# Layer 0 of a CIN kernel's first chunk built by selecting matmuls, the squares split from the loaded field tile, field rows stored two chunks ahead, and no dummy matmuls

### What is the reference?

```python
def _cin_layer(h, x0, W, b):                     # h: (B,H,D), x0: (B,32,D)
    z = jnp.einsum('bhd,bmd->bhmd', h, x0).reshape(bsz, H * M, d)
    return jax.nn.relu(jnp.einsum('bcd,oc->bod', z, W) + b[None, :, None])
...
e = stack of tbl_f[ids[:, f]], f = 0..31         # (B, 32, 64)
out0 = _cin_layer(e, e, W0, b0)                  # 128 outputs
next_hidden, direct0 = out0[:, :64], out0[:, 64:]
direct1 = _cin_layer(next_hidden, e, W1, b1)     # 64*32 products
z = sum over D of concatenate([direct0, direct1])
h = concatenate([z, dense_ctx]); relu(h@W_top1+b), relu(..@W_top2+b), ..@W_top3
```

### What was edited?

- Chunk 0 no longer goes through DRAM for layer 0. VectorE spreads the gathered rows over 512 columns (`spaced`, four operations), five float32 matmuls with 0/1 matrices make x4 and the four rotations in PSUM, VectorE multiplies them tile by tile, and the squares of chunk 0 come from `spaced_sq` in one float32 matmul.
- From chunk 1 on, the squares are taken from the loaded x4 tile: ScalarE writes the rounded square (sq_hi) and, on the partitions whose index modulo 4 is 2 or 3, the full square into PSUM; VectorE makes sq_t from both. The DRAM tensor sq_rows, its stores and its loads, and the six stages are gone. TensorE's squares matmul comes after the low part of the chunk before it.
- The rows of chunk t+1 are stored before the loads of chunk t; the first three chunks are stored ahead of the loop. The layer-1 weights are loaded in four parts, after the first loads of fields. The low part of the weights is made by GpSimd.
- Layer 1's first two groups of chunk 0 are not split but multiplied in float32. In chunk 0, TensorE does group 0, then layer 0 of chunk 1, then group 1 and the rest, and then the spreading matmuls of chunk 1.
- GpSimd issues no gather during chunk 0. WARM is (0, 0, 0): no dummy matmul is left.

```diff
 SPLIT = 3
 NZ, NH, NL = 4, 3, 3
 XB, RB = 3, 2
+AHEAD = 2
 FIRST_GATHERS = 16
-STAGES = [(0, 1), (1, 2), (2, 4), (4, 8), (8, 12), (12, 16)]
-STAGE_AT = {0: 2, 1: 3, 4: 4, 8: 5}
-WARM = (46, 6)
+WARM = (0, 0, 0)
 
 
 def parts(t, k):
 
-    return 0 if (t, k) == (T - 1, HT - 1) else SPLIT
-
-
-GROUPS = [("L0", 0, 0)]
-for _t in range(T):
+    return 0 if (t, k) in ((0, 0), (0, 1), (T - 1, HT - 1)) else SPLIT
+
+
+
+GROUPS = [("L0", 0, 0), ("L1", 0, 0), ("L0", 1, 0)] + [("L1", 0, k) for k in range(1, HT)]
+for _t in range(1, T):
     if _t + 1 < T:
         GROUPS.append(("L0", _t + 1, 0))
     GROUPS += [("L1", _t, k) for k in range(HT)]
...
@@ -228,45 +239,51 @@
 
         @block.sync
         def _(sp):
-            sp.dma_start(ids_sb[:, :, :], ids.rearrange("n p f -> p n f")).then_inc(ids_loaded, 16)
-            sp.dma_start(c0[:, :], pack0).then_inc(pack0_loaded, 16)
-            sp.dma_start(w0_parts, pack_w0).then_inc(w0_loaded, 16)
-            sp.dma_start(w1_t[:, :, :, :].rearrange("p j k o -> p (j k o)"), w1).then_inc(w1_loaded, 16)
-
-            for t in range(T):
+            def store_rows(t):
                 sp.wait_ge(gathered[t], 16 * IPC)
                 mine = emb[:, t * IPC:(t + 1) * IPC, :].rearrange("p i d -> p (i d)")
                 for copy in range(2):
                     sp.dma_start(x_rows[t, copy * F:(copy + 1) * F, :].rearrange("f (g c) -> (f g) c", g=G),
-                                 mine).then_inc(x_stored, 16)
-                sp.wait_ge(x_stored, 32 * (t + 1))
+                                 mine).then_inc(x_stored[t % (AHEAD + 1)], 16)
+
+            def load_pairs(t):
+                sp.wait_ge(x_stored[t % (AHEAD + 1)], 32 * (t // (AHEAD + 1) + 1))
+                if t > RB:
+                    sp.wait_ge(sq_masked, t - RB)
                 if t >= RB:
-                    sp.wait_ge(x4_ready, t - RB + 1)
+                    sp.wait_ge(z_ready, at0(t - RB) + 1)
                 sp.dma_start(x4[:, t % RB, :], rows_of(t, 0, [[C, F], [0, P // F], [1, C]])
                              ).then_inc(x4_loaded[t % RB], 16)
-                if t >= RB:
-                    sp.wait_ge(z_ready, at0(t - RB) + 1)
                 for a in range(L0_TILES):
                     sp.dma_start(rot[:, t % RB, a, :], rows_of(t, 4 * a + 1, [[C, F], [C, 4], [1, C]])
                                  ).then_inc(rot_loaded[t % RB], 16)
-                stage = [n for n, (t0, t1) in enumerate(STAGES) if t0 <= t < t1][0]
-                sp.wait_ge(sq_low, stage + 1)
-                for part, src in enumerate((sq_hi, sq_lo)):
-                    sp.dma_start(sq_rows[t, part].rearrange("f (g c) -> (f g) c", g=G),
-                                 src[:, gather_cols(t, t + 1)].bitcast(F32)).then_inc(sq_stored, 16)
+
+            def load_fields(t):
+                sp.wait_ge(x_stored[t % (AHEAD + 1)], 32 * (t // (AHEAD + 1) + 1))
                 if t >= XB:
                     sp.wait_ge(z_ready, at1(t - XB, HT - 1) + 1)
                 for j in range(XT):
                     sp.dma_start(x_t[:, t % XB, j, :], rows_of(t, MT * j, [[0, RT], [C, MT], [1, C]])
                                  ).then_inc(x_loaded[t % XB], 16)
-                sp.wait_ge(sq_stored, 32 * (t + 1))
-                if t >= RB:
-                    sp.wait_ge(out0_ready, t - RB + 1)
-                for part in range(2):
-                    sp.dma_start(sq_t[part * H:(part + 1) * H, t % RB, :].bitcast(F32),
-                                 bass.AP(sq_rows.tensor, (t * 2 + part) * F * C, [[C, F], [0, 2], [1, C]])
-                                 ).then_inc(sq_loaded[t % RB], 16)
-                if t == 2:
+
+            sp.dma_start(ids_sb[:, :, :], ids.rearrange("n p f -> p n f")).then_inc(ids_loaded, 16)
+            sp.dma_start(cr[:, :], pack_r).then_inc(pack_r_loaded, 16)
+            sp.dma_start(w0_parts, pack_w0).then_inc(w0_loaded, 16)
+            store_rows(0)
+            sp.dma_start(c0[:, :], pack0).then_inc(pack0_loaded, 16)
+            load_fields(0)
+            store_rows(1)
+            load_pairs(1)
+            store_rows(2)
+            for k in range(HT):
+                sp.dma_start(w1_t[:, k, :, :].rearrange("p j o -> p (j o)"), w1[k]).then_inc(w1_loaded[k], 16)
+            load_fields(1)
+            for t in range(2, T):
+                if t + 1 < T:
+                    store_rows(t + 1)
+                load_pairs(t)
+                load_fields(t)
+                if t == 3:
                     sp.dma_start(top[:, :], pack_top).then_inc(top_loaded, 16)
                     sp.dma_start(feat_a[0:H, :], dense).then_inc(top_loaded, 16)
 
@@ -297,33 +314,36 @@
             for i in range(FIRST_GATHERS):
                 gather(i)
             done = FIRST_GATHERS
+            for k in range(HT):
+                pool.wait_ge(w1_high, k + 1)
+                pool.tensor_tensor(w1_lo[:, k, :, :], w1_t[:, k, 0:SPLIT, :], w1_hi[:, k, :, :],
+                                   ALU.subtract).then_inc(w1_split, 1)
             for t in range(T):
                 for k in range(HT):
                     if parts(t, k):
                         low_part(t, k)
-                    if k % 2 and done < BC // G:
...
-            def square(stage):
-                t0, t1 = STAGES[stage]
-                for t in range(t0, t1):
-                    act.wait_ge(gathered[t], 16 * IPC)
-                if stage >= 1:
-                    act.wait_ge(sq_low, stage)
-                cols = slice(0, (t1 - t0) * GC)
-                rows = emb[:, t0 * IPC:t1 * IPC, :].rearrange("p i d -> p (i d)")
-                nc.scalar.activation(sqf[:, cols], rows, ACT.Square).then_inc(squared, 1)
-                act.wait_ge(squared, stage + 1)
-                nc.scalar.copy(sq_hi[:, gather_cols(t0, t1)], sqf[:, cols]).then_inc(sq_high, 1)
+            def square_high(t):
+                act.wait_ge(x4_loaded[t % RB], 16 * ((t + RB - 1) // RB))
+                if t > RB:
+                    act.wait_ge(sq_ready, t - RB)
+                nc.scalar.activation(sq_hi[:, t % RB, :], x4[:, t % RB, :], ACT.Square).then_inc(sq_high, 1)
+
+            def square_masked(t):
+                act.wait_ge(z_ready, at0(t) + 1)
+                nc.scalar.activation(p_x4[:, :], x4[:, t % RB, :], ACT.Square, scale=low_row).then_inc(sq_masked, 1)
 
             def copy_x4(t):
-                act.wait_ge(x4_loaded[t % RB], 16 * (t // RB + 1))
-                if t >= 1:
-                    act.wait_ge(z_ready, at0(t - 1) + 1)
+                act.wait_ge(x4_loaded[t % RB], 16 * ((t + RB - 1) // RB))
...
@@ -354,29 +374,39 @@
                     act.wait_ge(high_used, h - NH + 1)
                 nc.scalar.copy(z_hi[:, h % NH, :, :], z[:, n % NZ, 0:SPLIT, :]).then_inc(zh_ready, 1)
 
+            act.wait_ge(x4_built, 1)
+            nc.scalar.copy(x4[:, 0, :], p_x4[:, :]).then_inc(x4_copied, 1)
+            act.wait_ge(spaced_ready, G)
+            nc.scalar.activation(spaced_sq[:, :], spaced[:, :], ACT.Square).then_inc(spaced_squared, 1)
             act.wait_ge(pack0_loaded, 16)
             nc.scalar.copy(sq_w_hi[:, :], w0_sq).then_inc(sq_w_high, 1)
-            square(0)
-            act.wait_ge(w1_loaded, 16)
-            nc.scalar.copy(w1_hi[:, :, :, :], w1_t[:, 0:SPLIT, :, :]).then_inc(w1_high, 1)
-            square(1)
-            copy_x4(0)
-            copy_x4(1)
             relu_out0(0)
             hidden_high(0)
-            for t in range(T):
+            copy_x4(1)
+            square_high(1)
+            for k in range(HT):
+                act.wait_ge(w1_loaded[k], 16)
+                nc.scalar.copy(w1_hi[:, k, :, :], w1_t[:, k, 0:SPLIT, :]).then_inc(w1_high, 1)
+            square_masked(1)
+            high_part(0, 2)
+            relu_out0(1)
+            hidden_high(1)
+            high_part(0, 3)
+            copy_x4(2)
+            square_high(2)
+            for t in range(1, T):
+                if t + 1 < T:
+                    square_masked(t + 1)
                 high_part(t, 0)
+                high_part(t, 1)
                 if t + 2 < T:
                     copy_x4(t + 2)
-                high_part(t, 1)
-                if t in STAGE_AT:
-                    square(STAGE_AT[t])
+                    square_high(t + 2)
                 high_part(t, 2)
                 if t + 1 < T:
                     relu_out0(t + 1)
                     hidden_high(t + 1)
-                if t >= 1:
...
@@ -394,13 +424,6 @@
         @block.vector
         def _(dve):
 
-            def square_low(stage):
-                t0, t1 = STAGES[stage]
-                dve.wait_ge(sq_high, stage + 1)
-                cols = gather_cols(t0, t1)
-                nc.vector.tensor_tensor(sq_lo[:, cols], sqf[:, 0:(t1 - t0) * GC], sq_hi[:, cols],
-                                        ALU.subtract).then_inc(sq_low, 1)
-
             def z_free(n):
                 if n >= NZ:
```

(153 more changed lines are left out.)

25 lines of the change are left out of this document (18 added, 7 removed).

### What does the profiler show before the change?

How to read it: one execution, slowest core, us unless ns; L and a number is a source line. 1 busy time by engine, 2 the same in 40 slices (tenths; PEclk the granted TensorE clock), 3 DMA queues, 4 the chain that set the end, 5 groups by cost and what they waited for, 6 DMA issues and landing times.

```text
span 346.4 us, 3911 instructions; the slowest of 8 cores (332.3 to 346.4 us)
## 1 busy us (share of the span) xinstructions
PE 313.4 (90%) x1005; PEld 204.7 (59%) x1005; DVE 229.2 (66%) x138; ACT 139.9 (40%) x149; POOL 250.3 (72%) x100
## 2 busy tenths in 40 slices
PE   2929393994999999999999999999999999999997
PEld 1814152653657576666667576666575766666766
DVE  1210649628958486877768486899696968776900
ACT  1201044135444433553533442574645354453503
POOL 4760066846797969678978966769979798888850
PEclk9976786786688888888888889999999999999999
DMA  7597966586967655267666566567577673000000
GB/s 176 130 246 149 264 154 145 171 201 195 244 156 222 170 167 172 75 168 165 164 176 155 127 169 169 133 165 203 168 168 183 159 210 103 2 0 1 0 2 0
DMA packets 34487, 50.47 MB, mean 146 GB/s; under 512 B 4705, under 2 KB 12962, under 8 KB 34210
## 3 DMA queue, kind: packets, MB, share of 16 engines
q1 hardware_dynamic: 33442, 49.17, 54.7%
q0 software_dynamic: 1024, 1.05, 2.1%
HBM read 46.01 MB, written 4.19 MB: 145 GB/s over the span
## 4 chain that ended last, share of the span: by engine, by line
PE 73%; DMA 8%; issue 7%; SPq 7%; DVE 3%; ACT 2%; ACTq 0%; DVEq 0%
PE p_out L520 24%; PE p_out L511 16%; PE p_out L491 14%; PE p_out L530 12%; PE hid L502 4%; DMA x_rows<-emb 4%; DMA x<-x_rows 2%; DMA sq_rows<-sq_lo 2%; SPq L260 1%; SPq L250 1%; DVE z L425 1%; SPq L266 1%; DVE sq_lo L401 1%; ACT z_hi L355 1%; PE p_out L494 1%
## 5 line engine op out<-in xcount | busy, mean ns | idle before, releaser
L294 POOL TENSOR_TENSOR z_lo<-z,z_hi 128x1536 fp32r<-128x1536 f32 x63 | 218.1, 3481 | 72.6 <-ACT z_hi L355 53.0
L425 DVE TENSOR_TENSOR z<-x_t,hid 128x2048 f32<-128x2048 f32 x64 | 143.6, 2282 | 43.3 <-PE p_out L491 36.2
L355 ACT CAST z_hi<-z 128x1536 fp32r<-128x1536 f32 x63 | 93.0, 1477 | 130.2 <-DVE z L425 118.0
L520 PE MATMUL p_out<-z_hi,w_hi 128*128 128x512 f32 x189 | 107.6, 569 | 0.0
L520 PE MATMUL p_out<-z_hi,w_lo 128*128 128x512 f32 x189 | 78.9, 418 | 0.0
L491 PE MATMUL p_out<-z,w_t 128*128 128x512 f32 x128 | 68.0, 682 | 11.7 <-DVE z L415 11.7
L511 PE MATMUL p_out<-z,w_t 128*128 128x512 f32 x134 | 75.5, 651 | 0.0
L530 PE MATMUL p_out<-z_lo,w_hi 128*128 128x512 f32 x189 | 57.8, 416 | 0.0
L491 PEld LDWEIGHTS p_out<-z,w_t 128*128 128x128 f32 x128 | 27.8, 219 | 42.4 <-issue 41.1
L520 PEld LDWEIGHTS p_out<-z_hi,w_hi 128*128 128x128 f32 x189 | 39.1, 207 | 23.2 <-issue 17.5
L520 PEld LDWEIGHTS p_out<-z_hi,w_lo 128*128 128x128 f32 x189 | 39.0, 206 | 23.1 <-issue 17.5
(11 more groups left out here) (37 smaller groups left out, 99.5 us busy)
## 6 DMA issues: line engine op xcount, KB each, us to landing
rot<-x_rows SPq DMA_DIRECT2D x64, 256.0 KB
x_t<-x_rows SPq DMA_DIRECT2D x64, 256.0 KB
x<-x_rows SPq DMA_DIRECT2D x16, 256.0 KB
sq_t<-sq_rows SPq DMA_DIRECT2D x32, 128.0 KB
x_rows<-emb SPq DMA_DIRECT2D x32, 64.0 KB
top<-pack_top SPq DMA_DIRECT2D x1, 1028.0 KB
w_t<-w SPq DMA_DIRECT2D x1, 1024.0 KB
sq_rows<-sq_hi SPq DMA_DIRECT2D x16, 64.0 KB
```

Source lines behind the costliest of these rows:

```text
L294: pool.tensor_tensor(z_lo[:, h % NL, :, :], z[:, n % NZ, 0:SPLIT, :], z_hi[:, h % NH, :, :], ALU.subtract).then_inc(zl_ready, 1)
L355: nc.scalar.copy(z_hi[:, h % NH, :, :], z[:, n % NZ, 0:SPLIT, :]).then_inc(zh_ready, 1)
L425: nc.vector.tensor_tensor(z[:, n % NZ, :, :], x_t[:, t % XB, :, :], hid[k][:, :].unsqueeze(1).to_broadcast([P, XT, C]), ALU.mult).then_inc ...
L520: last = nc.tensor.matmul(p_out1[t % 2][:, :], w[:, j, k, :], z_hi[:, h % NH, j, :], start=False, stop=False)
```

### How long did it take before?

| | before |
|---|---|
| time, median of 3 | 349.72 us (347.9 to 351.38) |
| the profiled execution: its time / span of its slowest core (core 0) | 348.02 us / 346.4 us |
| spans of the other cores | 332.3 us (core 2), 332.4 (core 3), 343.3 to 346.0 (the rest) |
| mean granted TensorE clock | 0.875 on core 0, 0.949 on core 2 |
| busy: TensorE / GpSimd / VectorE / ScalarE | 313.4 / 250.3 / 229.2 / 139.9 us |
| DMA | 50.47 MB, mean 146 GB/s |

### What was expected?

TensorE was taken to bound the kernel once fed. The sum was 349.7 - 12 (start) - 10 (stages) - 6 (DRAM waits) + 1 (fallen clock) = 323 us; predicted 322 us, range 303 to 333.

### Faster or slower?

The kernel now needs 6.1% less time.

| | before | changed |
|---|---|---|
| time, median (lowest to highest) | 350.55 us (347.9 to 352.15) | 328.15 us (326.1 to 331.52) |
| ratio, 95% interval | | 0.939 (0.919 to 0.959) |
| the profiled execution: its time / span of its slowest core | 348.02 / 346.4 us | 326.1 / 324.5 us (core 1) |
| busy on that core: TensorE / GpSimd / VectorE / ScalarE | 313.4 / 250.3 / 229.2 / 139.9 us | 301.2 / 246.4 / 224.7 / 150.5 us |
| DMA | 50.47 MB | 43.19 MB |

On a held core TensorE's granted clock was 0.81 for a stretch, in the profiles 140 to 160 us long; on a core at full clock it was 1.00 from about 65 us on, apart from a few us at the lower of its two levels behind most times that TensorE had stood idle.

The account below looks back on a forecast made before the run.

Parts of the forecast that it names:

- 10 us on these stages: Squares' stages in chunks 0, 1, 4 and 8: 12 us of TensorE idle time and half clock, less 2 for new squares.
- 12 us on the earlier start of chunk 0: Kernel start: first group of layer 1 at 28 to 30 us instead of chunk 1's layer 0 at 41.67; 12 us gained.
- the first group of layer 1 at 28 to 30 us: Chunk 0 on TensorE: layer 1 was to begin at 28 to 30 us, from gathered rows at about 11.6 us.
- The ten new matmuls: Start of chunk 0: five selecting, four of layer 0 and one for squares, float32, 512 columns, estimated at 11 to 13 us.
- fewer waits on the DRAM trip: Early chunks: fewer waits for data going through DRAM, 6 us gained.
- The clock was forecast to stay at 0.81 on the slowest core: TensorE's granted clock, 0.81 from 140 to 200 us before, was to stay, paying back part of the idle time won.
- full clock throughout: Whole kernel with TensorE never held at the lower granted clock: about 304 us.
- its slower case: Without the dense start the clock stays at 0.81 to the end: 317 + 28 + 9, 354 us; slower given 0.02.
- The forecast that the dummies save nothing: Dummy matmuls at the start lie in a wait, so taking them out saves nothing by itself.
- The fallen clock in the first matmuls: First matmuls of the kernel run at a fallen clock, 1 us added to the time.

### Why the time fell by 22 us, and why the prediction's total was right and two of its terms were not

**The main cause is the squares' stages.** Before, ScalarE squared and rounded the gathered rows of several chunks at once, and VectorE subtracted, in the middle of chunks 0, 1, 4 and 8. The spans of single cores are compared here, those at full clock and those whose clock was held at 0.81 for a long stretch each with their like. With only the new squares put into the kernel before, core spans fell from 333.2 to 307.45 us at full clock and from 347.25 to 330.55 where the clock was held at 0.81; the whole change gave 305.05 and 323.25. With only the last four stages' work taken out, stores and loads of squares left as they were, they fell to 313.15 and 333.2. The timeline of before (core 2) shows one stage, in chunk 1 (start, duration, instruction, [idle before]):

```profile
74.41 3.50 POOL L294 TENSOR_TENSOR z_lo<-z,z_hi 128x1536 fp32r<-128x1536 f32 x1 [4.82 <-ACT z_hi L355]
...
75.55 2.90 DVE L401 TENSOR_TENSOR sq_lo<-sqf,sq_hi 128x512 fp32r<-128x512 f32 x1 [9.13 <-ACT sq_hi L321]
...
78.38 4.47 DVE L425 TENSOR_TENSOR z<-x_t,hid 128x2048 f32<-128x2048 f32 x2
...
84.64 1.19 PE L502 MATMUL hid<-hl,sel_r 128*128 128x512 f32 x2 [5.90 <-DVE hl L431]
```

VectorE stood still for 9.13 us, since the subtraction stood ahead of the third product in its order and ScalarE came to the squares late: it had waited 6.30 us for the load of the field tile of chunk 3, which it copies first. Then the subtraction itself took 2.90 us. TensorE had nothing from 78.74 to 84.64 us, 5.90 us, and worked at the lower level of its clock for some 4 us behind that (0.43 us for an fp32r matmul and not 0.23). Behind the stages of chunks 0 and 8 it was idle for 7.00 and 2.75 us on this core. Without the four stages' work ScalarE still waited 6.71 us for that tile, and TensorE's idle times were 0.96 and 1.22 us (core 3). Chunks 1 and 2 began 27.6 us apart and chunks 2 and 3 24.7 us, where a chunk takes 16.4.

**The prediction put 10 us on these stages, and that term was mis-sized.** It took the 14.0 us that VectorE was busy with these subtractions and one stretch with 4.04 us of 10 busy. The same row of the page had the idle time before them, 24.1 us, of which 20.4 waited for ScalarE's rounding (us in all, times, the longest):

```profile
DVE sq_lo L401 <- ACT sq_hi L321: 20.4, 4, 9.1
```

Busy and idle together are 38 us of VectorE. The effect of the new squares was 26 us at full clock and 17 on held cores. On a held core TensorE is slower over a chunk and hid part of VectorE's delay: its idle times behind the stages were 5.96, 4.61 and 0.66 us on before's core 0, against 7.00, 5.90 and 2.75.

**The prediction put 12 us on the earlier start of chunk 0, with the first group of layer 1 at 28 to 30 us, and both missed.** The ten new matmuls took 10.8 us (11 to 13 forecast). But the group began at 29.3 to 34.0 us, by core: on four cores it waited for the layer-1 weights, now loaded late, and on four ScalarE stood idle for 12 to 14 us before its relu, for something the profile only calls remote. The forecast set it against layer 0 of chunk 1, at 41.67 us before, and that one, now second, began only 2.3 us earlier (39.35 us on core 1). What the prediction lacked altogether is what comes after, and what the new order gives without the selecting matmuls. With the start put back to DRAM and all else changed, layer 0 of chunk 1 began at 39.7 to 40.9 us; with the new start, over twelve cores at full clock in two profiles, it began 3.0 us earlier in the median. At the start of chunk 3 1.2 us of that were left, and the spans were 305.05 us against 306.35. On the way, in chunk 1, TensorE ran dry for 1.9 us behind ScalarE's relu (on core 5 at 61.8 us) and on nine of the twelve ran at the lower level behind it (core 5: 0.75 granted in the mean from 61.7 to 68 us), so that this chunk took 20.1 to 20.2 us; with the start by DRAM it ran dry for 1.5 us, the clock did not fall, and the chunk took 18.2. With the new squares alone it took 16.4, without a gap; so the gap comes with the new order, and which part of it is open. With the weights loaded earlier the first group came 3 to 6 us sooner on five cores, and the spans were 305.25. GpSimd did not take the lead back, though it was busy for 19.5 of 20 us there: with a third of its subtraction left out the spans were 305.3.

On held cores the rest of the change did pay: the whole change lies 7 us under the new squares alone (323.25 against 330.55 us). How much of it is the start was not measured, as the kernel with the old start had no held core. At 0.81 no gap opened (chunks 2 and 3 of the changed kernel's held core 1 lie 19.6 us apart, the steady value 19.2), and full clock came back at about 181 us on two cores and 198 on two others, against 210 before. As the measured comparison was one of held cores, the parts are 17 us for the squares and 7 for the rest, by core spans; the slowest core's time fell by 22.4.

**A further 6 us for fewer waits on the DRAM trip** has no measurement of its own. Stores two ahead, the order of loads, the weights' new place and all else besides the start and the squares gave together 307.45 to 306.35 us at full clock.

**The clock was forecast to stay at 0.81 on the slowest core, and did;** this brought the total near: 323 by the sum, 328.15 measured, as too much for the start and the trip (18 forecast, about 7 found) nearly made up for too little for the squares (10 forecast, 17 found on held cores). That the errors cancelled is luck. For full clock throughout the prediction said 304 us; two executions like that took 309.6 and 309.8. (The parts it gave for its slower case, 28 at the start, 257 of work and 9 at the end, add up to 294 at full clock and not to 304.) The forecast that the dummies save nothing was right: without them the kernel before took 1.0015 times as long (0.9967 to 1.0064). The fallen clock in the first matmuls cost more than the 1 us allowed: the first float32 group of layer 1 took 5.85 us, and 3.6 at full clock (2.3 us). The way to a slower kernel, 0.81 to the end without the dense start, did not come: in the changed kernel 0.81 ended earlier than before. Nor did the dummies decide it: one execution of the kernel before with them (369.36 us) and one without (367.06 us) had cores at a mean granted clock of 0.81, that is, held nearly from start to end.

### What carries over to other kernels?

When an instruction stands in the middle of an in-order engine's work, its busy time does not give its price: what counts is how long the engine behind it runs dry, its clock included. The idle time ahead of the instruction belongs to the reading, so read both columns of the row (here 14.0 us busy and 24.1 idle, for 17 to 26 us of effect), and ask what the engine that feeds it waits for in its turn. Work that is batched over many tiles and set into the order at a few places is worth spreading one tile at a time behind inputs that are there anyway: 15 small steps (0.74 us each on VectorE) left no hole here, where the work of four batches cost 20 us. A lead at the start counts only if the chain behind it keeps up; look for the first place where the fed engine would run dry, for with the clock's fall behind it it can take much of the lead back in one step.

### What did the runs show of the hardware that I had not expected?

A VectorE operation that reads two tiles in SBUF gets held up beside GpSimd. The same 128x512 subtraction took 0.70, 2.90 and 3.90 us on before's core 2; those of 2.90 and 3.90 began while GpSimd was at a subtraction and ended 0.5 us after it did (77.91 and 78.45 us, in the timeline above). The new one, which reads one tile in SBUF and one in PSUM, took 741 to 743 ns fifteen times out of fifteen, thirteen of them in the same stretch of time as a GpSimd subtraction (core 1):

```profile
L447 DVE SCALAR_TENSOR_TENSOR sq_t<-sq_hi,c,p_x x15: 741/742/743, 37.7 to 283.4; 128x512 fp32r<-128x512 f32 x15
```

The Trainium skill, GPSIMD Engine Reference, section "Key points", says that GpSimd shares its SBUF interfaces with VectorE and contends with VectorE instructions that have two SBUF inputs; this case's trace agrees, with 2.90 and 3.90 us against 0.70.

TensorE's granted clock was 0.81 for 140 to 160 us on some cores and 1.00 on others of the same execution, always the two cores of a pair alike (0 and 1, 2 and 3, and so on), and on other pairs the next time. It cost before 14 us of span and the changed kernel 18 to 20. In the profiles it was there when steady work began (50 us before, 38 us after) and ended by itself, at 181 to 210 us, with TensorE still fully busy; in two executions of 76 it lasted nearly to the end. No run here shows what starts or ends it; leaving out the dummies did not change it.

On cores 0 to 3 of the changed kernel's profiled execution, ScalarE's first relu came 12 to 14 us after its last instruction, though the matmul it waited for had ended 6 to 8 us earlier; on the other cores it followed that matmul within 1 us. With a third of GpSimd's subtraction left out cores 4 to 7 had the same. What held it is open.
